# A fused gated cross-attention and ternary feed-forward kernel: operations of the head put in another order, unread products added, one set of norm factors computed in two parts

## The chip, the cores and the metric

The kernel runs on one core of one Trainium2 chip. The metric is the device time of one execution in microseconds (us). Before the change three runs took 377.16, 377.33 and 378.56 us; their median, 377.33 us, is the time that the change is measured against.

## The reference, cut to what matters

`x` and `ctx` are 128 sequences of 64 tokens with 128 features, the mask has 128 by 64 entries, and there are 16 heads of width 8.

```python
x = x + tanh(g_xattn) * attention(layernorm(x), ctx, ctx, mask, Wq, bq, Wk, bk, Wv, bv)
x = x + tanh(g_ffn)   * ffn(layernorm(x), w_up, w_down)

# attention: softmax over the keys of q.k (no scale), masked keys get -1e10 added
# ffn: ternary_linear(gelu(ternary_linear(x, w_up)), w_down)
# ternary_linear: weights to -1, 0 or 1 by half of their mean absolute value;
#                 every row of the input divided by its root mean square
```

The feed-forward part so needs for every token two factors of a layer norm that is followed by a division by the root mean square; the kernel computes them from the variance with powers.

## The kernel before, in words

**Tiles.** Two sequences make a pair, a tile of 128 tokens. Four pairs make a group, and there are 16 groups (`GROUPS`). A group's attention is done in two units of two pairs. All of `X` stays in SBUF, so the attention of all groups runs first, and then the feed-forward part of all groups.

**Stages.** The five engines have programs of their own, each with a head (the first two groups, written out), a function `step(g, parity)` for every group and an `ffn_step(i, parity)` for every group of the second part. `groups` writes the first and last of these out as plain code (there `g` is an `int`) and makes a hardware loop of the rest. All order between engines is by semaphores, written by hand; each engine works in the order of its own program.

**TensorE** (`pe`): `transpose_group` transposes the normalised tokens (L887) and multiplies the context with a mixing matrix that handles the mask (L893). `project` makes queries and keys (L904), `project_v` the values (L912). `key_scores` makes scores from which VectorE takes maxima (L927), `transpose_maxima` turns these (L935), `query_scores` makes the scores again with the maxima subtracted through the matrix `pick` (L948 and L953), and `weighted_values` multiplies probabilities with values (L965). `keep_busy(count)` issues products of the identity with itself whose result nobody reads (L881); `transpose_group` takes a number `fill` of them between its transposes and its context products.

**VectorE** (`dve`): `stats` and `aggregate` (L566, L572) for the layer norm, `masked_means` (L579) for the mixing matrix, `spread_v` (L651), `maxima` (L660), `split_maxima` (L667, L669), `take_maxima` (L675), `normalise` (L681, L684). In its head it fills `exp_all`, the columns with which ScalarE masks the exponentials (eight instructions on L741 and L742), and `pick` (L745), and clears the value buffers `v_b[0]` (L639) and `v_b[1]` (L756). At the end of step 0 it sums the feed-forward weights (L707, L708).

**GpSimd** (`pool`): `layer_norm` (L308, L310, L315, L320), `own_keys` (L333) and `mix_keys` (L347) for the mixing matrix, `key_columns` (L328), `residual` (L353). In the head it clears `qm[1]` and `km[1]` (L365, L366). For the second part `ffn_scalars` computes the factors of a group in five steps (L375 to L383, two of them powers), `ffn_norm` applies them (L392, L395), and `ffn_root` takes the root of the mean square of the hidden layer (L423), which VectorE's `scale` and `finish` (L831 to L851) need for the output of the group.

**SyncE** (`sp`) issues the loads, the spreading of queries and keys within SBUF, and the stores. The head of ScalarE (`act`) and the exponentials (L480) are not touched by the change.

The order in the head of VectorE and GpSimd, around the change:

```python
spread_v(0, 0, 0); spread_v(0, 0, 1)        # dve
exp_all columns (L741, L742); pick (L745)
maxima(0, (0, 1)); stats(2, 0); maxima(0, (2, 3)); split_maxima(0)
aggregate(0); take_maxima(0, 0); masked_means(2, 0); clear v_b[1] (L756); step(0, 0)

layer_norm(0, 0); own_keys(1); layer_norm(1, 1); mix_keys(1, 1)      # pool
clear qm[1], km[1]; key_columns(0, 0); layer_norm(2, 0); mix_keys(2, 0); step(0, 0)
```

In the second part `ffn_step` of GpSimd has the factors of group 14 in step 0 and those of group 15 in step 3, behind `ffn_root` and `ffn_norm` of the step.

Of the kernel before, what the change touches and what calls it, by code (L numbers as in the profile page):

```python
# [38 lines left out]
P = 128  # L39
# [5 lines left out]
def program(nc, x, ctx, mask, g_xattn, g_ffn, Wq, bq, Wk, bk, Wv, bv, w_up, w_down, out):  # L45
# [23 lines left out]
    with ExitStack() as stack:  # L69
# [217 lines left out]
        def _(pool):  # L287
# [24 lines left out]
            def layer_norm(g, parity):  # L312

                norm_factor(g, parity)
                pool.tensor_tensor(ln_c[:, :, :], X[:, bass.ds(g * GP, GP), :],  # L315
                                   ln_mv[parity][:, :, 0:1].to_broadcast([P, GP, P]), ALU.subtract).then_inc(s_centred, 1)
                pool.wait_ge(s_ln, g * LN_STEPS + LN_STEPS)
                pool.wait_ge(s_centred, g + 1)
                need(pool, s_xT_ps, g - 1)
                pool.tensor_tensor(xn[parity][:, :, :], ln_c[:, :, :],  # L320
                                   ln_rs[:, :].unsqueeze(2).to_broadcast([P, GP, P]), ALU.mult).then_inc(s_xn, 1)

            def key_columns(g, parity):

                if isinstance(g, int) and g == 0:
                    pool.wait_ge(s_maskT, 1)
                need(pool, s_prob, (g - 1) * BG)
                pool.tensor_copy(exp_sb[parity][:, :, :], exp_all[:, bass.ds(g * BG, BG), :]).then_inc(s_exps, 1)  # L328
# [6 lines left out]

            def mix_keys(g, parity):

                if isinstance(g, int) and g == 1:
                    pool.wait_ge(s_xn, 2)
                else:  # L340
                    own_keys(g)
                need(pool, s_cT_ps, g - 1)
                pool.wait_ge(s_mix_mean, g + 1)
                pool.wait_ge(s_mix_own, g + 1)
                for b in range(2):
                    rows = slice(S * b, S * b + S)
                    last = pool.tensor_tensor(mix[parity][rows, :, rows], mix_mean[rows, :, :], mix_own[rows, :, :], ALU.add)  # L347
                last.then_inc(s_mix, 1)
                pool.wait_ge(s_mix, g + 1)
# [15 lines left out]
            pool.memset(qm[1][:, :, :, :, :].bitcast(F32), 0.0).then_inc(s_zero[1], 1)  # L365
            pool.memset(km[1][:, :, :, :, :].bitcast(F32), 0.0).then_inc(s_zero[1], 1)  # L366
            key_columns(0, 0)
            layer_norm(2, 0)
            mix_keys(2, 0)

            def ffn_scalars(g, parity):

                base = g * NORM_STEPS
                pool.wait_ge(f_stats, g + 1)
                pool.tensor_tensor(f_root[:, :], f_var[:, :], half_exp[:, :], ALU.pow).then_inc(f_norm, 1)  # L375
                pool.tensor_copy(f_mean[:, bass.ds(g * GP, GP)], f_mv[parity][:, :, 0]).then_inc(f_norm, 1)
                root = f_root[:, :].rearrange("p (t e) -> p t e", e=2)
                pool.wait_ge(f_norm, base + 2)
                pool.tensor_tensor(f_den[:, :], root[:, :, 1], rms_eps[:, :], ALU.mult).then_inc(f_norm, 1)
                pool.wait_ge(f_norm, base + 3)  # L380
                pool.tensor_tensor(f_den[:, :], f_den[:, :], root[:, :, 0], ALU.add).then_inc(f_norm, 1)
                pool.wait_ge(f_norm, base + 4)
                pool.tensor_tensor(f_inv[:, bass.ds(g * GP, GP)], f_den[:, :], minus_one_exp[:, :], ALU.pow).then_inc(f_norm, 1)  # L383

            def ffn_norm(g, parity):
                if isinstance(g, int) and g < 2:
# [38 lines left out]
            def ffn_step(i, parity):  # L425
                if exists(i - 2):
                    ffn_root(i - 2)
                if exists(i + 4):
                    ffn_norm(i + 4, parity)
                if isinstance(i, int) and i == 0:  # L430
                    ffn_scalars(GROUPS - 2, 0)
                if isinstance(i, int) and i == 3:
                    ffn_scalars(GROUPS - 1, 1)

            residual(GROUPS * 2 - 1, 1)
            groups(pool, ffn_step, GROUPS + 2, head=4, tail=6)
# [114 lines left out]
        def _(dve):  # L551
# [17 lines left out]
            def aggregate(parity):  # L569

                for t in range(GP):
                    last = dve.bn_aggr(ln_mv[parity][:, t, :], ln_stats[parity][:, t, :])  # L572
                last.then_inc(s_stats, 1)
# [67 lines left out]
            def spread_v(g, parity, half):  # L641

                dve.wait_ge(s_v_ps, g * 2 + half + 1)
                if isinstance(g, int) and g == 1 and half == 0:
                    dve.wait_ge(s_vzero, 2)
                need(dve, s_pv_ps, g * 4 - 8 + half * 2 + 2)
                at = half * UB * HP * 2 * VC
                bank = ps_s[:, 512:1024] if isinstance(g, int) and g == 0 and half == 1 else ps_s[:, 0:512]
                for c in range(2):
                    rows = slice(64 * c, 64 * c + 64)  # L650
                    last = dve.tensor_tensor(  # L651
                        v_b[parity][rows, at:at + UB * HP * 2 * VC].rearrange("p (b n c e) -> p b n c e", b=UB, n=HP, c=2)[:, :, :, c, :],
                        bank[rows, :].rearrange("p (b n) -> p b n", b=UB)[:, :, 0:HP * VC].rearrange("p b (n e) -> p b n e", n=HP),
                        bv_b[rows, :, :].unsqueeze(1).to_broadcast([64, UB, HP, VC]), ALU.add)
                last.then_inc(s_vb, 1)
# [78 lines left out]
            dve.wait_ge(s_vzero, 1)  # L734
            spread_v(0, 0, 0)
            spread_v(0, 0, 1)
            by_batch = exp_all[:, :, :].rearrange("p (t b) i -> p t b i", b=2)
            for b in range(2):
                for c in range(2):
# [1 line left out]
                    dve.tensor_copy(by_batch[to, :, b, 0], ps_t[rows, 0:PAIRS])  # L741
                    last = dve.tensor_scalar(by_batch[to, :, b, 1], ps_t[rows, PAIRS:2 * PAIRS], NEG, None, ALU.mult)  # L742
            last.then_inc(s_maskT, 1)
            dve.wait_ge(s_setup, 2)
            dve.tensor_copy(pick[:, :, :], pick_c[:, 0:HQ].unsqueeze(2).to_broadcast([P, HQ, S])).then_inc(s_pick, 1)  # L745
            maxima(0, (0, 1))
            stats(2, 0)
            maxima(0, (2, 3))
# [4 lines left out]
            aggregate(0)  # L753
            take_maxima(0, 0)
            masked_means(2, 0)
            dve.memset(v_b[1][:, :], 0.0).then_inc(s_vzero, 1)  # L756

            def step(g, parity):
                more = known(g, 0, GROUPS - 1)
                after = known(g, 1, GROUPS)  # L760
                ahead = known(g, 0, GROUPS - 3)
                u = g * 2

                if after:
                    spread_v(g, parity, 1)
                if ahead:
                    stats(g + 3, 1 - parity)
                    dve.wait_ge(s_bn, g + 4)
                maxima(u + 1, (0, 1))
                if after:  # L770
                    normalise(u - 1, 1, 1)
                maxima(u + 1, (2, 3))
                split_maxima(u + 1)
                if ahead:
                    masked_means(g + 3, 1 - parity)
                    aggregate(1 - parity)
                if isinstance(g, int) and g == GROUPS - 3:
                    ternary_weights()
                if isinstance(g, int) and g == GROUPS - 1:
                    ffn_lo(1, 1)  # L780
                if isinstance(g, int) and g == 1:
                    weight_thresholds()
                take_maxima(u + 1, 1)
                if isinstance(g, int) and g == 1:
                    weights_below()
                normalise(u, 0, 0)


                if more:
                    spread_v(g + 1, 1 - parity, 0)  # L790
                if isinstance(g, int) and g == 0:
                    weight_sums()
                if after:
                    ffn_stats(g - 1)
                    dve.wait_ge(f_bn, g)
                if more:
                    maxima(u + 2, (0, 1))
                normalise(u, 0, 1)
                if more:
                    maxima(u + 2, (2, 3))  # L800
                    split_maxima(u + 2)
                if after:
                    ffn_variance(g - 1, 1 - parity)
                if isinstance(g, int) and g == GROUPS - 2:
                    ffn_lo(0, 0)
                if more:
                    take_maxima(u + 2, 0)
                normalise(u + 1, 1, 0)
# [68 lines left out]
        def _(pe):  # L877
# [167 lines left out]
            def step(g, parity):  # L1045
# [9 lines left out]
                key_scores(g, parity, 1, 1)  # L1055
                if known(g, 1, GROUPS):
                    weighted_values(g - 1, 1 - parity, 1, 1)
                key_scores(g, parity, 1, 2)
                key_scores(g, parity, 1, 3)
                pe.wait_ge(s_prob, g * BG + 2)  # L1060
                if soon:
                    transpose_group(g + 2, parity)
                elif more:
                    transpose_weights(0)
                    transpose_weights(1)
                else:
                    ffn_transpose(1, 1)
# [106 lines left out]
```

## Time and profile before

| quantity | before |
|---|---|
| median of three runs | 377.33 us |
| the profiled execution's own time | 379.76 us |
| its span, first to last instruction | 378.0 us |
| TensorE busy | 364.1 us, 96% of the span |
| VectorE busy | 301.7 us, 80% |
| GpSimd busy | 229.6 us, 61% |
| ScalarE busy | 218.5 us, 58% |
| mean granted clock of TensorE | 0.991 |

The profile is of one execution. Its own time is 2.43 us above the median of the three runs. Busy shares are averages over a head of some 40 us, 16 attention steps and 16 feed-forward steps. A granted clock of 1.00 is 2.4 GHz, one of 0.50 is 1.2 GHz.

### The profile page before, as it was taken

The page shows a single profiled execution, that of the slowest core. Times are in us where ns is not written, and L with a number is a line of the kernel's source. Part 1 is how long each engine was busy: PE and PEld are TensorE (multiplying, and loading weights), DVE is VectorE, ACT ScalarE, POOL GpSimd, SP SyncE. Part 2 cuts the span into 40 slices and gives each one's busy share as a digit, 9 for nine tenths or more (in the row PEclk, how much of TensorE's full clock was granted, in tenths as well). Part 3 has the DMA queues.
Part 4 walks back from the last instruction along what each step waited for, and adds up shares of the span by engine and source line. Part 5 has one row for each costly group of instructions (what it writes and reads, how often), then busy time and mean ns, then how long its engine had stood idle before and what let it go on. Part 6 is the DMA issues. An engine that isn't in the chain of part 4 may idle for free.

```text
span 378.0 us, 16939 instructions
## 1 busy us (share of the span) xinstructions
PE 364.1 (96%) x6668; PEld 312.1 (83%) x6668; DVE 301.7 (80%) x926; ACT 218.5 (58%) x358; POOL 229.6 (61%) x304
## 2 busy tenths in 40 slices
PE   7978999999999999999999999989999999999996
PEld 7856888888888888888888888867798888989895
DVE  6995898898988988889889898788385666657566
ACT  2533656546555665466656754653967557475670
POOL 5758155757658567576585673456777856466243
PEclk9996999999999999999999999999999999999999
DMA  6652132342323322423234202200001011010203
GB/s 178 172 127 67 35 101 54 81 123 49 83 62 83 104 56 69 117 49 84 63 82 105 50 17 51 43 22 2 2 3 57 28 41 44 28 55 28 56 29 86
DMA packets 56503, 24.42 MB, mean 65 GB/s; under 512 B 28752, under 2 KB 54288, under 8 KB 56464
## 3 DMA queue, kind: packets, MB, share of 16 engines
q1 hardware_dynamic: 55072, 23.41, 24.3%
q8 instruction: 28, 0.46, 0.6%
q10 hardware_dynamic: 1392, 0.46, 0.6%
q14 instruction: 11, 0.09, 0.1%
HBM read 11.27 MB, written 4.19 MB: 41 GB/s over the span
## 4 chain that ended last, share of the span: by engine, by line
PE 81%; DVE 6%; issue 2%; POOL 1%; ACT 1%; DVEq 1%; POOLq 0%
PE ps_o L965 17%; PE ps_o L1121 15%; PE ps_s L927 10%; PE ps_q L948 8%; PE ps_q L904 7%; PE ps_q L893 4%; PE ps_s L912 4%; PE ps_q L1135 2%; PE ps_s L984 2%; PE ps_s L985 2%; PE ps_q L984 2%; PE ps_q L985 2%; PE ps_s L935 2%; PE ps_q L953 2%; DVE nmax L660 2%
## 5 line engine op out<-in xcount | busy, mean ns | idle before, releaser
L480 ACT ACTIVATE prob<-ps_q,exp_sb 128x512 f32<-128x512 f32 x128 | 92.5, 774 | 92.3 <-PE ps_q L953 83.8
L660 DVE TENSOR_REDUCE nmax<-ps_s 128x8 f32<-128x512 f32 x128 | 82.3, 685 | 5.6 <-PE ps_s L927 2.5
L965 PE MATMUL ps_o<-v_b,prob 128*64 128x54 f32 x2048 | 80.4, 227 | 0.0
L965 PEld LDWEIGHTS ps_o<-v_b,prob 128*64 128x64 f32 x2048 | 68.1, 139 | 13.0 <-issue 3.4
L1121 PE MATMUL ps_o<-wdT,h 128*128 128x128 f32 x480 | 57.7, 278 | 0.6 <-DVE ctx_in L851 0.6
L1121 PEld LDWEIGHTS ps_o<-wdT,h 128*128 128x128 f32 x480 | 54.9, 192 | 1.1 <-issue 0.6
L353 POOL TENSOR_TENSOR X<-X,attn 128x256 f32 (+1 forms) x32 | 23.3, 729 | 51.8 <-DVE attn L684 51.4
L927 PE MATMUL ps_s<-km,qm 128*128 128x256 f32 x256 | 51.6, 316 | 2.3 <-DVE nmax L660 1.4
L927 PEld LDWEIGHTS ps_s<-km,qm 128*128 128x128 f32 x256 | 35.6, 188 | 17.3 <-DVE v_b L651 7.7
L948 PE MATMUL ps_q<-qm,km 32*64 32x256 f32 x1024 | 43.5, 395 | 1.2 <-DVE nmaxT L675 0.9
L423 POOL TENSOR_TENSOR rt<-mean_sq,half_exp 128x4 f32<-128x4 f32 x16 | 29.0, 1811 | 19.7 <-DVE mean_sq L818 19.6
L538 ACT ACTIVATE prob<-h 128x2048 f32<-128x2048 f32 x16 | 30.7, 1918 | 1.0 <-DVE sq_pair L824 1.0
L651 DVE TENSOR_TENSOR v_b<-ps_s,bv_b 64x288 f32<-64x288 f32 x64 | 29.1, 455 | 2.5 <-issue 1.3
L375 POOL TENSOR_TENSOR f_root<-f_var,half_exp 128x8 f32<-128x8 f32 x16 | 26.4, 1648 | 5.5 <-DVE f_var L701 4.5
L392 POOL TENSOR_TENSOR ln_c<-X,f_mean 128x512 f32<-128x512 f32 (+1 forms) x16 | 16.7, 1042 | 20.3 <-PE ps_q L974 19.9
L490 ACT CAST xh<-ps_q 128x512 fp32r<-128x512 f32 x16 | 9.4, 586 | 30.9 <-PE ps_q L974 30.9
L948 PEld LDWEIGHTS ps_q<-qm,km 32*64 32x64 f32 x1024 | 20.8, 132 | 6.2 <-issue 2.1
L953 PE MATMUL ps_q<-nmaxT,pick 32*64 32x256 bf16 x512 | 24.2, 268 | 0.0
L347 POOL TENSOR_TENSOR mix<-mix_mean,mix_own 64x256 f32<-64x256 f32 x30 | 21.8, 727 | 3.4 <-POOL mix_own L333 2.4
L468 ACT ACTIVATE q<-ps_q,b_c 128x128 f32<-128x128 f32 x64 | 18.3, 369 | 7.4 <-PE ps_q L904 6.6
L912 PE MATMUL ps_s<-wvT,cT 128*64 128x72 f32 x512 | 22.2, 231 | 0.0
L681 DVE RECIPROCAL rden<-ps_o 128x16 f32<-128x16 f32 x64 | 16.3, 254 | 7.3 <-PE ps_o L965 6.9
(139 smaller groups left out, 683.4 us busy)
## 6 DMA issues: line engine op xcount, KB each, us to landing
X<-in_x SPq DMA_DIRECT2D x16, 256.0 KB, 2.9
ctx_in<-in_ctx SPq DMA_DIRECT2D x16, 256.0 KB, 3.2
qm<-q SPq DMA_DIRECT2D x64, 64.0 KB, 2.1
km<-k SPq DMA_DIRECT2D x61, 64.0 KB, 2.0
out<-ctx_in SPq DMA_DIRECT2D x15, 256.0 KB, 2.3
mask_rep<-in_mask_BxS_ik SPq DMA_DIRECT2D x32, 64.0 KB, 3.1
wu_in<-in_L_ffn_w_up SPq DMA_DIRECT2D x1, 256.0 KB, 4.4
wd_in<-in_L_ffn_w_down SPq DMA_DIRECT2D x1, 256.0 KB, 5.0
```

The lines of the kernel that those rows point to most:

```text
L423: pool.tensor_tensor(rt[:, :], mean_sq[:, :], half_exp[:, 0:GP], ALU.pow).then_inc(f_rt, 1)
L480: act.activation(prob[:, b].rearrange("p n s -> p (n s)"), ps_q[:, 512 * b:512 * b + 512], ACT.Exp, scale=cols[:, 0:1], bias=cols[:, 1:2]) ...
L538: act.activation(sq[:, :, :], h[parity][:, :, :], ACT.Square).then_inc(f_sq, 1)
L651: last = dve.tensor_tensor(v_b[parity][rows, at:at + UB * HP * 2 * VC].rearrange("p (b n c e) -> p b n c e", b=UB, n=HP, c=2)[:, :, :, c, ...
L660: dve.tensor_reduce(nmax[:, :, :, a], ps_s[:, 512 * (a % 2):512 * (a % 2) + 512].rearrange("p (h b s) -> p h b s", h=2, b=UB), AX.X, ALU.m ...
L904: last = pe.matmul(ps_m[32 * b:32 * b + 32, TOK * bank + P * a:TOK * bank + P * a + P], w[:, 32 * a:32 * a + 32], src[:, :, b, :], start=T ...
L912: last = pe.matmul(ps_s[64 * c:64 * c + 64, 512 * bank + P * b:512 * bank + P * b + HP * VC], cT[parity][:, half, b, :], wvT[:, c].rearran ...
L927: last = pe.matmul(dst[:, 256 * h:256 * h + 256], qm[parity][:, unit, a, 2 * h:2 * h + 2, :].rearrange("p j s -> p (j s)"), km[parity][:, ...
L948: pe.matmul(ps_q[64 * c:64 * c + 64, 512 * b + 256 * half:512 * b + 256 * half + 256], km[parity][rows, b, unit, a, :].bitcast(F32), qm[pa ...
L953: last = pe.matmul(ps_q[64 * c:64 * c + 64, 512 * b + 256 * half:512 * b + 256 * half + 256], pick[rows, a, :], nmaxT[unit][rows, :], star ...
L965: last = pe.matmul(ps_o[64 * b:64 * b + 64, 512 * pair + 64 * n:512 * pair + 64 * n + VW], prob[:, pair * 2 + b, n, :], v_b[parity][:, at: ...
L1121: last = pe.matmul(dst, h[parity][:, c, P * t:P * t + P], wdT[:, c, :], start=c == 0, stop=c == FC - 1)
```

## The change

VectorE: the filling of `pick` stands in front of the eight instructions of `exp_all`; the clearing of `v_b[1]` moves from the end of the head into step 0, behind `masked_means` and `aggregate` and in front of `take_maxima(1, 1)`. GpSimd: `own_keys(2)` stands in front of `layer_norm(2, 0)`, and `mix_keys(2, 0)` waits in its place for the normalised tokens of group 2. TensorE: three unread products between the second and the third key score of step 0, and three more between transposes and context products of group 2. GpSimd, second part: the first of the five factor steps of group 15 (a power of eight columns) stands at the end of step 2, the other four stay in step 3.

```diff
             def mix_keys(g, parity):
-                if isinstance(g, int) and g == 1:
-                    pool.wait_ge(s_xn, 2)
+                if isinstance(g, int) and g in (1, 2):
+                    pool.wait_ge(s_xn, g + 1)
                 else:
                     own_keys(g)
...
             key_columns(0, 0)
+            own_keys(2)
             layer_norm(2, 0)
             mix_keys(2, 0)

-            def ffn_scalars(g, parity):
-                base = g * NORM_STEPS
+            def ffn_factor_roots(g):
                 pool.wait_ge(f_stats, g + 1)
                 pool.tensor_tensor(f_root[:, :], f_var[:, :], half_exp[:, :], ALU.pow).then_inc(f_norm, 1)
+            def ffn_factors(g, parity):
+                base = g * NORM_STEPS
                 pool.tensor_copy(f_mean[:, bass.ds(g * GP, GP)], f_mv[parity][:, :, 0]).then_inc(f_norm, 1)
...
+            def ffn_scalars(g, parity):
+                ffn_factor_roots(g)
+                ffn_factors(g, parity)
...
                 if isinstance(i, int) and i == 0:
                     ffn_scalars(GROUPS - 2, 0)
+                if isinstance(i, int) and i == 2:
+                    ffn_factor_roots(GROUPS - 1)
                 if isinstance(i, int) and i == 3:
-                    ffn_scalars(GROUPS - 1, 1)
+                    ffn_factors(GROUPS - 1, 1)
...
             spread_v(0, 0, 0)
             spread_v(0, 0, 1)
+            dve.wait_ge(s_setup, 2)
+            dve.tensor_copy(pick[:, :, :], pick_c[:, 0:HQ].unsqueeze(2).to_broadcast([P, HQ, S])).then_inc(s_pick, 1)
             by_batch = exp_all[:, :, :].rearrange("p (t b) i -> p t b i", b=2)
...
             last.then_inc(s_maskT, 1)
-            dve.wait_ge(s_setup, 2)
-            dve.tensor_copy(pick[:, :, :], pick_c[:, 0:HQ].unsqueeze(2).to_broadcast([P, HQ, S])).then_inc(s_pick, 1)
             maxima(0, (0, 1))
...
             masked_means(2, 0)
-            dve.memset(v_b[1][:, :], 0.0).then_inc(s_vzero, 1)
...
                 if ahead:
                     masked_means(g + 3, 1 - parity)
                     aggregate(1 - parity)
+                if isinstance(g, int) and g == 0:
+                    dve.memset(v_b[1][:, :], 0.0).then_inc(s_vzero, 1)
...
                 if known(g, 1, GROUPS):
                     weighted_values(g - 1, 1 - parity, 1, 1)
+                if isinstance(g, int) and g == 0:
+                    keep_busy(3)
                 key_scores(g, parity, 1, 2)
                 key_scores(g, parity, 1, 3)
                 pe.wait_ge(s_prob, g * BG + 2)
                 if soon:
-                    transpose_group(g + 2, parity)
+                    transpose_group(g + 2, parity, 3 if isinstance(g, int) and g == 0 else 0)
```

## Rows read from the trace of the kernel before

**Rows 1.** The page's first part: busy time, share of the span, instructions
```profile
PE 364.1 (96%) x6668; PEld 312.1 (83%) x6668; DVE 301.7 (80%) x926; ACT 218.5 (58%) x358; POOL 229.6 (61%) x304
```

**Rows 2.** Timeline of TensorE, head: start, duration, group; in brackets idle before and releaser
```profile
19.72 0.73 PE L927 MATMUL ps_s<-km,qm 128*128 128x256 f32 x4
...
22.04 1.10 PE L927 MATMUL ps_s<-km,qm 128*128 128x256 f32 x4 [0.57 <-DVE nmax L660]
22.98 1.27 PE L881 MATMUL ps_o<-ident 128*128 128x128 f32 x10
...
28.97 1.10 PE L927 MATMUL ps_s<-km,qm 128*128 128x256 f32 x4 [0.84 <-DVE nmax L660]
...
31.64 2.05 PE L893 MATMUL ps_q<-mix,ctx_in 128*128 128x128 f32 x8 [1.14 <-POOL mix L347]
```

**Rows 3.** Stretch, length, busy PE, PEld, DVE, ACT, POOL; granted clock, DMA share, GB/s
```profile
31.20:37.90 6.70, 6.26 (x74) 5.27 (x82) 2.90 (x12) 0.59 (x1) 5.20 (x8) 0.50 0.34 96
```

**Rows 4.** Timeline of VectorE, head and first step
```profile
18.46 2.80 DVE L745 CAST pick<-pick_c 128x256 bf16<-128x256 f32 x1
21.29 1.29 DVE L660 TENSOR_REDUCE nmax<-ps_s 128x8 f32<-128x512 f32 x2
...
26.40 1.06 DVE L756 MEMSET v_b<- 128x1206 f32 x1 [0.20 <-issue]
...
38.68 0.68 DVE L708 TENSOR_REDUCE w_sum<-wd_in 128x1 f32<-128x512 f32 x1
```

**Rows 5.** Timeline of GpSimd, head
```profile
16.00 1.50 POOL L347 TENSOR_TENSOR mix<-mix_mean,mix_own 64x256 f32<-64x256 f32 x2
17.56 1.81 POOL L365 MEMSET qm<- 128x2048 f32 x1
19.30 1.81 POOL L366 MEMSET km<- 128x2048 f32 x1
...
25.56 0.20 POOL L308 TENSOR_TENSOR ln_ve<-ln_mv,ln_eps 128x4 f32<-128x4 f32 x1 [4.18 <-DVE ln_mv L572]
...
29.22 0.61 POOL L333 TENSOR_TENSOR mix_own<-ident_c,own_all 128x256 f32<-128x256 f32 x1
30.00 1.50 POOL L347 TENSOR_TENSOR mix<-mix_mean,mix_own 64x256 f32<-64x256 f32 x2 [0.17 <-POOL mix_own L333]
```

**Rows 6.** Timelines of GpSimd, VectorE and TensorE, second part
```profile
274.96 0.66 POOL L379 TENSOR_TENSOR f_den<-f_root,rms_eps 128x4 f32<-128x4 f32 x1
...
285.97 1.96 POOL L423 TENSOR_TENSOR rt<-mean_sq,half_exp 128x4 f32<-128x4 f32 x1 [0.54 <-DVE mean_sq L818]
...
292.01 1.64 POOL L375 TENSOR_TENSOR f_root<-f_var,half_exp 128x8 f32<-128x8 f32 x1
...
292.37 1.23 DVE L824 TENSOR_TENSOR sq_pair<-prob 128x1024 f32<-128x1024 f32 x1
...
297.18 0.74 DVE L835 TENSOR_TENSOR rs<-rt_inv,tanh_g 128x4 f32<-128x4 f32 x1
...
299.45 3.81 PE L1121 MATMUL ps_o<-wdT,h 128*128 128x128 f32 x32 [0.57 <-DVE ctx_in L851]
```

**Rows 7.** Timelines of VectorE, then of GpSimd, around 247 us
```profile
246.72 0.75 DVE L667 CAST nmax_hl<-nmax 128x32 bf16<-128x32 f32 x1
...
246.39 1.04 POOL L392 TENSOR_TENSOR ln_c<-X,f_mean 128x512 f32<-128x512 f32 x1
247.51 1.09 POOL L395 TENSOR_TENSOR xn<-ln_c,f_inv 128x512 f32<-128x512 f32 x1
```

**Rows 8.** Chain that ended last, in order of time, 30 to 55 us
```profile
38.75 0.17 PE ps_q L953 x7
...
43.21 0.61 PE ps_o L965 x16
...
46.38 0.17 PE ps_q L953 x7
...
49.39 0.89 PE ps_q L893 x8
```

## The prediction, made before the changed kernel was run

> **What bounds the kernel now.** I read the page's busy shares first: TensorE is busy for 96% of the span [rows 1], so what can be gained lies where it idles or runs slowly. Its timeline of the head shows three kinds of pause that the change is near: 0.57 and 0.84 us in which key scores wait for VectorE's maxima, and 1.14 us in which the context products of group 2 wait for GpSimd's mixing matrix [rows 2]. Next the windows by stretch: from 31.2 to 37.9 us the granted clock is 0.50, the lower of the two levels (1.2 GHz), although TensorE is busy for 6.26 of 6.70 us there [rows 3]. It fell behind the row of pauses. Then the timelines of VectorE and GpSimd, for what ended these waits: the cast that fills `pick` took 2.80 us and ended at 21.26, in front of the first maximum [rows 4], and it ended just behind two clearings on GpSimd that ran without a gap from 17.56 to 21.11 [rows 5]. So it was held by GpSimd, not by its own work. Last the second part: TensorE waits there once, 0.57 us at 299.45, for VectorE's output of a group, which waited for GpSimd [rows 6].
>
> **`pick` first.** It would start at some 16.7 us, beside two additions that end at 17.50, with some 0.06 us to the first clearing [rows 5]. If it is held by the second addition, it ends near 17.6. A cast at 246.72 behaved just so: it lasted 0.75 us, to 247.47, through an addition that ended at 247.43, and was done before the next began at 247.51 [rows 7]. The mask columns then end at 18.7 to 19.3 instead of 18.43; their readers start later than 21 us on GpSimd and behind 25 us on TensorE, so that costs nothing. The first maximum is then bound by the first two of the four score products at 19.72 [rows 2], done near 20.15, and not by the cast: 21.29 becomes 20.2. VectorE's row behind it is unbroken, so maxima, their split and the aggregate all come **1.1 us** earlier, and with them TensorE's transposed maxima and scores, and GpSimd's norm of group 2, which had idled 4.18 us for the aggregate at 25.56 [rows 5]. The bounds are 0 (the cast is held as before) and 1.1.
>
> The Trainium skill (SBUF — State Buffer, Who interferes with whom) says that a cast from SBUF may need ports that GpSimd also uses, and that the one that starts second is blocked until the first has finished. The two casts above agree with it; by it alone the order of issue would decide, and the cast would win against the clearings.
>
> **`own_keys(2)` first.** 0.61 us leaves the line between the norm and the mixing matrix [rows 5] and lies in the 4.18 us of idle time. In its place the matrix waits for GpSimd's own result, some 0.1 us. From the end of the norm (29.26, close to the start at 29.22) to the matrix at 30.00 there were 0.74 us; 0.15 to 0.2 stay, so **0.55 us** goes. The context products move from 31.64 to 29.97.
>
> **`v_b[1]` later.** Its 1.06 us [rows 4] stood in front of the statistics and the maxima of unit 1 and made most of the 0.84 us wait. That wait lies beside GpSimd's line, which ends last, so on its own it gives nothing more, but without it the matrix would find TensorE late. In step 0 the clearing runs from about 30.95 to 32.0 and holds `take_maxima(1)`, wanted at 31.9. The 0.1 us lies beside TensorE's second half of weighted values and the value projection (about 1.1 us); were that cover gone it would cost 0.1, with a late aggregate up to 1.06.
>
> **Six unread products.** Five took 1.27 us [rows 2], so three take 0.76. The first three lie from 26.9 to 27.65, where the next score could start at 27.4: 0.25 us late, made good because the fourth score waits for the next maximum at 28.0 anyway. The other three run from 28.9 to 29.6, before the matrix is there at 29.97. Cost 0, at most 1.5 if all stood in the way.
>
> **The clock.** The pauses of 0.57, 0.84 and 1.14 us shrink to none, none and about 0.4. If the clock then stays at 2.4 GHz, the work from 31.64 to 38.92 (7.28 us) takes what the same work took at that level: 0.89 for the context products and 43.21 to 46.55 for the rest, 4.23 together [rows 8]. That is **3.05 us**, with bounds 0 and 3.05.
>
> **What is late next.** VectorE's weight sums (the second at 38.68, 0.68 us [rows 4]) stand in front of the maxima of the next unit. With TensorE faster they end at about 35.2, the second maximum at 36.55, and the score that needs it could start at 36.28: 0.27 us back.
>
> **The factors in halves.** The power at 292.01 (1.64 us [rows 6]) moves to about 285.4. It is in front of the root that started at 285.97, which ends up to 1.1 us later; VectorE's output of that group then ends near 290.7, and TensorE wants it at 292.2, so that is covered. The four steps left start at 292.0, but now beside VectorE's 1.23 us addition at 292.37; a short step beside such a one took 0.66 at 274.96 [rows 6]. With one or two held, the next root still comes 0.5 us earlier, and VectorE's L835, which took 0.74 because it fell on GpSimd's next subtraction, escapes it. Then TensorE's 0.57 us is gone. If one more is held, all comes as before. Bounds 0 and **0.57**; I take 0.57, as the first steps start before that addition.
>
> **Sum.** 1.1 + 0.55 + 3.05 − 0.27 + 0.57 = 5.0, from the profiled execution's 379.76: 374.8. That execution is 2.43 us above the median of 377.33, and the slow clock alone is 3.05. I take it that the timed runs mostly lacked that fall, and that the changed kernel, in which it is gone, takes the profiled sum in every run: **374.8 us**, 2.5 below the median.
>
> The Trainium skill (TensorE: Matmul & The Clock Gate, What's actually happening) says that the moment of the clock's change differs from run to run of one kernel. No run here shows it; by it, anything from none to all of the 3.05 would come off a timed run.
>
> **Rivals.** (1) The timed runs had the whole fall too, and the profiled one is longer for other causes. Then all 5.0 comes off the median: 372.3. For it: the clock column is all that the trace can show of a run; against it: the 2.43 us, and 378.56 among the three times. (2) Only the waits of the head go, since the clock falls in both kernels or in neither, and the factor steps are held: 377.33 − 1.65 = 375.7. For it: a pause of 0.9 us behind the five unread products and one of 0.6 behind the transposed maxima stay. (3) The unread products stand in the way, because scores and matrix come earlier than I reckon, or the clearing holds `take_maxima`: 1.0 of the 1.65 goes, 376.7. (4) Slower: the cast misses the 0.06 us gap at 17.50 and is held by both clearings as before, to 21.26. Then the eight mask columns (1.7 us) follow it, the first maximum comes at 23.0 instead of 21.29, and all behind it 1.7 us later: 377.33 + 1.7 − 0.55 − 0.57 = 377.9, and with a longer fall of the clock up to 381. It decides as soon as the cast ends behind 19.5. Against it: the cast at 246.72 got in between two instructions 0.08 us apart.
>
> **How the numbers follow.** Forecast 0.40, (1) 0.28, (2) 0.20, (3) 0.07, (4) 0.05. A measurement of this kernel can tell about 0.5%, here 1.89 us, from no change: faster means below 375.4, slower above 379.2. Forecast: 0.33 of its 0.40 is below. (1) all. (2) lies just above; 0.04 of it is below. So faster 0.65; slower 0.03, from (4); the rest, 0.32, the same. The range reaches from 372.0, just under (1), to 376.9, just over (3); left out are (4), and some of (1) should its terms be larger.
>
> **What would show it.** Right: the cast at 16.7 takes under 1 us; the first maximum starts near 20.2; context products of group 2 start near 30.0; no stretch at 0.50 between 28 and 40 us, and the chain from there to the next key scores some 3 us shorter; no wait of L1121 for L851. Wrong: a cast of over 2 us, a clock of 0.50 behind 28 us, L893 waiting for matrix and not shifted by 1.6, unread products behind which a ready score stands, or a new wait of TensorE for VectorE in steps 0 and 1 of more than 0.3 us.

## The result, and the profile after

The changed kernel takes 374.98 us in the median of eight runs (374.60 to 375.14); the kernel before, run beside it, 377.94 (376.38 to 379.69, eight runs). The ratio is 0.9917, with a 95% interval of 0.9892 to 0.9942; the slowest of the eight is faster than the fastest run of before. The profiled execution of after has a span of 372.8 us and a time of 374.6.

The order in which to read the traces is the one of the prediction. First TensorE's timeline of the head, now of the kernel after (start, duration, group; in brackets the idle time before and what ended it):

```profile
19.37 0.74 PE L939 MATMUL ps_s<-km,qm 128*128 128x256 f32 x4
...
21.05 0.73 PE L939 MATMUL ps_s<-km,qm 128*128 128x256 f32 x4
...
26.59 0.83 PE L893 MATMUL ps_o<-ident 128*128 128x128 f32 x6
27.36 1.10 PE L939 MATMUL ps_s<-km,qm 128*128 128x256 f32 x4
28.30 0.60 PE L899 MATMUL ps_q<-ident,xn 128*128 128x128 f32 x4
28.74 0.83 PE L893 MATMUL ps_o<-ident 128*128 128x128 f32 x6
29.61 1.13 PE L905 MATMUL ps_q<-mix,ctx_in 128*128 128x128 f32 x8
```

Against [rows 2] the idle times of 0.57, 0.84 and 1.14 us are gone, and the context products of group 2 (29.61) stand 10.24 us behind the first key scores (19.37) instead of 11.92 (31.64 behind 19.72): 1.68 us less. The first key scores themselves are 0.35 us earlier, in a stretch that the change does not touch (the last section shows why).

VectorE's timeline shows the cast in its new place and the first maxima, the clearing in step 0 and the copy that it is in front of:

```profile
16.24 0.30 DVE L749 CAST pick<-pick_c 128x256 bf16<-128x256 f32 x1
...
19.91 1.29 DVE L671 TENSOR_REDUCE nmax<-ps_s 128x8 f32<-128x512 f32 x2 [1.66 <-PE ps_s L939]
...
30.56 1.06 DVE L788 MEMSET v_b<- 128x1206 f32 x1 [0.20 <-issue]
31.60 0.42 DVE L686 CAST nmaxT<-ps_s 128x256 bf16<-128x256 f32 x1
```

The cast takes 0.30 instead of 2.80 us [rows 4], and VectorE now waits 1.66 us for the scores, where before the first maximum stood behind the cast and the next scores waited for it. Third, GpSimd's timeline beside it:

```profile
15.65 1.50 POOL L347 TENSOR_TENSOR mix<-mix_mean,mix_own 64x256 f32<-64x256 f32 x2
17.21 1.81 POOL L365 MEMSET qm<- 128x2048 f32 x1
18.95 1.81 POOL L366 MEMSET km<- 128x2048 f32 x1
...
26.84 1.04 POOL L320 TENSOR_TENSOR xn<-ln_c,ln_rs 128x512 f32<-128x512 f32 x1
27.95 1.51 POOL L347 TENSOR_TENSOR mix<-mix_mean,mix_own 64x256 f32<-64x256 f32 x2
```

From the end of the norm (27.88) to the mixing matrix (27.95) it is 0.07 us where it was 0.74 [rows 5]. Windows by stretch (stretch, length, busy time of the five rows of engines, granted clock, DMA share, GB/s) show the clock:

```profile
24.00:31.00 7.00, 6.26 (x91) 5.30 (x92) 5.68 (x19) 3.57 (x6) 5.33 (x8) 1.00 0.24 54
31.00:36.00 5.00, 5.00 (x132) 4.16 (x128) 4.70 (x10) 1.95 (x4) 4.64 (x6) 1.00 0.48 134
```

No stretch at 0.50 is left, against [rows 3]. What is late instead is read from the chain that ended last, in order of time:

```profile
28.46 0.44 PE ps_q L899 x4
28.90 0.67 PE ps_o L893 x6
29.57 0.04 issue
29.61 1.13 PE ps_q L905 x8
...
32.17 0.54 PE ps_s L924 x16
...
32.73 0.45 DVE v_b L662
...
33.69 0.69 DVE w_sum L718
34.37 0.59 DVE w_sum L719
...
34.99 1.30 DVE nmax L671 x2
...
36.34 0.51 PE ps_s L939 x2
...
44.91 0.89 PE ps_q L905 x8
```

Two things are to be seen. The second group of unread products is on the chain: the matrix is ready at 29.46 (27.95 and 1.51), the products end at 29.57. It costs next to nothing: in the kernel before the context products started 0.14 us behind the end of the matrix [rows 2, rows 5], here they start 0.15 behind it. And VectorE's weight sums are on it, in front of the maxima. From the context products of group 2 to those of group 3 (29.61 to 44.91) it is 15.30 us, against 17.75 before (31.64 [rows 2] to 49.39 [rows 8]): 2.45 less.

Second part: timelines of GpSimd, VectorE and TensorE around the down projection that waited.

```profile
288.01 1.11 POOL L385 TENSOR_TENSOR f_den<-f_den,f_root 128x4 f32<-128x4 f32 x1
289.20 1.45 POOL L387 TENSOR_TENSOR f_inv<-f_den,minus_one_exp 128x4 f32<-128x4 f32 x1
290.63 1.00 POOL L432 TENSOR_TENSOR rt<-mean_sq,half_exp 128x4 f32<-128x4 f32 x1
...
292.07 0.16 DVE L847 TENSOR_TENSOR rs<-rt_inv,tanh_g 128x4 f32<-128x4 f32 x1
...
287.64 3.84 PE L1135 MATMUL ps_o<-wdT,h 128*128 128x128 f32 x32
...
294.27 1.94 PE L1135 MATMUL ps_o<-wdT,h 128*128 128x128 f32 x15
```

Two short steps are held beside VectorE's addition (1.11 us where the same step took 0.20 in the trace before, 1.45 where it took 1.01), the scale step escapes the subtraction (0.16 instead of 0.74 [rows 6]), and the down projection starts without a wait. The spans differ by 5.2 us: 0.35 in front of the first key scores, 1.68 up to the context products of group 2, 2.45 from there to group 3, 0.65 at the down projection, and less than 0.1 elsewhere.

### The profile page after: what moved, and what is told of

Read it like the earlier page. It is cut to its first block, busy times and chain, and to the rows that moved or that the text cites. A ratio compares the mean times of both kernels' runs of the same rounds, so it can differ in the third digit from the quotient of the medians.

```text
span 372.8 us, 16964 instructions
## 1 busy us (share of the span) xinstructions
PE 360.6 (97%) x6680; PEld 309.4 (83%) x6680; DVE 299.2 (80%) x926; ACT 218.5 (59%) x358; POOL 229.9 (62%) x304
## 4 chain that ended last, share of the span: by engine, by line
PE 84%; DVE 10%; issue 3%; ACT 1%; DVEq 1%
PE ps_o L977 17%; PE ps_o L1135 15%; PE ps_s L939 10%; PE ps_q L916 8%; PE ps_q L960 7%; PE ps_q L905 4%; PE ps_s L924 4%; DVE nmax L671 3%; PE ps_q L1149 2%; PE ps_s L996 2%; PE ps_s L997 2%; PE ps_s L947 2%; PE ps_q L996 2%; PE ps_q L997 2%; PE ps_q L965 2%
## 5 line engine op out<-in xcount | busy, mean ns | idle before, releaser
L977 PE MATMUL ps_o<-v_b,prob 128*64 128x54 f32 x2048 | 79.5, 226 | 0.0
L977 PEld LDWEIGHTS ps_o<-v_b,prob 128*64 128x64 f32 x2048 | 67.3, 137 | 12.9 <-issue 2.9
L432 POOL TENSOR_TENSOR rt<-mean_sq,half_exp 128x4 f32<-128x4 f32 x16 | 28.0, 1752 | 18.4 <-DVE mean_sq L830 18.2
```

The source lines that it names most:

```text
L432: pool.tensor_tensor(rt[:, :], mean_sq[:, :], half_exp[:, 0:GP], ALU.pow).then_inc(f_rt, 1)
L977: last = pe.matmul(ps_o[64 * b:64 * b + 64, 512 * pair + 64 * n:512 * pair + 64 * n + VW], prob[:, pair * 2 + b, n, :], v_b[parity][:, at: ...
```

## The experiments

Each run lists its own mean granted clock, so that executions of one kernel can be told apart. Beside the experiments stood 72 executions of the kernel before:

| clock of the execution | count | times, us |
|---|---|---|
| 0.998 or more | 11 | 375.97 to 376.40 |
| 0.998 or more | 22 | 376.97 to 377.83 |
| 0.998 or more | 2 | 378.26, 379.06 |
| 0.994 to 0.995 | 13 | 377.06 to 377.91 |
| 0.994 to 0.995 | 9 | 378.71 to 379.10 |
| 0.991 or less | 9 | 378.59 to 379.17 |
| 0.991 or less | 6 | 379.57 to 379.93 |

At the full clock alone there are two levels some 1.1 us apart, and two executions above both that nothing here explains; a lower mean clock adds to both levels. At 0.991 or less the same two levels stand again, 2.5 us higher (medians of 378.76 and 379.76 against 376.24 and 377.31). The profiled execution of before, at 0.991 and 379.76 us, is one of the longest kind. The mean clock tells how much of an execution ran at the lower clock, not where; only a profiled execution shows where. The experiments had to explain both the levels and the clock.

**The unread products taken away, and alone.**

```diff
-                if isinstance(g, int) and g == 0:
-                    keep_busy(3)
...
-                    transpose_group(g + 2, parity, 3 if isinstance(g, int) and g == 0 else 0)
+                    transpose_group(g + 2, parity)
```

> The changed kernel without its six unread products. My theory (the products keep the clock at 2.4 GHz in two pauses, and cost nothing): in some executions the granted clock falls to 0.50 behind 28 us, the times spread over more than 1 us, median 375.2 to 377. Rival 1 (the other edits alone shortened the pauses enough): 374.8 to 375.2, spread under 0.6 us, no stretch at 0.50. Rival 2 (the products hold back ready work): 374.3 to 374.7.

Median 375.24 us (12 runs), 0.9947 of before (0.9916 to 0.9979). Eight runs are at 374.86 to 375.30 and a clock of 0.998 or more, one at 377.02 and full clock; three are at 0.995 or 0.991 with 376.75, 378.49 and 379.14. The profiled execution is the one of 377.02. In it the weights were loaded late (TensorE idled 2.12 us for them, up to 7.69), the cast began behind the start of the first clearing (18.61) and was held by it, and two of the three pauses are there, but shorter:

```profile
18.98 1.58 DVE L749 CAST pick<-pick_c 128x256 bf16<-128x256 f32 x1
...
29.77 1.10 PE L939 MATMUL ps_s<-km,qm 128*128 128x256 f32 x4 [0.62 <-DVE nmax L671]
...
32.02 1.13 PE L905 MATMUL ps_q<-mix,ctx_in 128*128 128x128 f32 x8 [0.71 <-POOL mix L347]
```

So the products cost nothing that shows. The other edits make the pauses shorter, not none, and without the products the clock is lower in three of twelve executions, against none of the eight so far with them; that alone is too few to tell the two apart.

The reverse, with the same lines put into the kernel before:

> The kernel before with the six unread products and nothing else. My theory (the spread of the kernel before, 376.4 to 379.7, comes from the clock's fall in the head): no stretch at 0.50 between 28 and 40 us, times within 0.7 us of each other, median 376.3 to 376.9, about the fastest runs of the kernel before. Rival 1 (the spread has another cause, the fall costs the same in every run): spread still over 2 us. Rival 2 (products alone stand in front of ready scores): median 377.9 or more.

Median 377.37 (12 runs), 0.9975 of before (0.9956 to 0.9994). All twelve are at a clock of 0.999 or more, where 37 of the 72 of before are below 0.998. But the times still have the two levels, three at 376.39 to 376.64 and nine at 377.25 to 377.92: my expectation of one level was wrong. The profiled execution, at 377.34, is on the upper level, and in it the cast was held. That cast, the window of its trace that answers to [rows 3], and the chain:

```profile
18.37 2.96 DVE L745 CAST pick<-pick_c 128x256 bf16<-128x256 f32 x1
```

```profile
31.00:40.00 9.00, 8.43 (x190) 6.97 (x192) 7.38 (x20) 3.68 (x6) 6.79 (x10) 1.00 0.28 76
```

```profile
31.71 1.13 PE ps_q L893 x8
...
35.79 0.69 DVE w_sum L707
...
47.01 0.89 PE ps_q L893 x8
```

The context products start where they did (31.71, 31.64 before) and the way to group 3 takes 15.30 us, as in the changed kernel. So in the kernel before the products shorten no wait in front of group 2; they hold the clock, and that is worth 2.45 us in an execution in which it fell as in the profiled one.

**The cast back.**

```diff
             spread_v(0, 0, 1)
-            dve.wait_ge(s_setup, 2)
-            dve.tensor_copy(pick[:, :, :], ...).then_inc(s_pick, 1)
...
             last.then_inc(s_maskT, 1)
+            dve.wait_ge(s_setup, 2)
+            dve.tensor_copy(pick[:, :, :], ...).then_inc(s_pick, 1)
```

> The changed kernel with the cast that fills pick behind the mask columns again. My theory (GpSimd's two clearings hold the cast, and the whole head is later by that): the cast takes about 2.8 us at 18.1 us, the first maximum starts 1.0 us later, median 376.0 to 376.3 with the clock still at 1.00. Rival (the head has slack behind the first maxima, so the cast's place hardly counts): under 375.3.

Median 375.97 (8 runs), 0.9936 of before (0.9912 to 0.9960), all at 0.998 or more: six at 375.95 to 376.50, two at 374.88 and 375.08. The profiled one is that of 374.88. Its timelines of VectorE and GpSimd show why it is on the lower level; I had expected a cast of 2.8 us:

```profile
18.20 1.20 DVE L756 CAST pick<-pick_c 128x256 bf16<-128x256 f32 x1
...
17.46 1.80 POOL L365 MEMSET qm<- 128x2048 f32 x1
19.20 1.96 POOL L366 MEMSET km<- 128x2048 f32 x1
```

The cast got in between the clearings, at the end of the first, and it is the second clearing that is longer (1.96). In the traces of the kernel before and of the one with the products alone it waited for both. So the two levels go with whether the cast gets in between the clearings.

**The clearings moved out of the cast's way, in the kernel before.**

```diff
+            key_columns(0, 0)
             pool.memset(qm[1][:, :, :, :, :].bitcast(F32), 0.0).then_inc(s_zero[1], 1)
             pool.memset(km[1][:, :, :, :, :].bitcast(F32), 0.0).then_inc(s_zero[1], 1)
-            key_columns(0, 0)
```

> The kernel before with GpSimd's copy of the mask columns in front of its two clearings, so that these start behind 18.6 us, when the cast that fills pick has begun; VectorE's order is that of before. My theory (the cast took 2.8 us because GpSimd's clearings held it): the cast takes 0.2 to 0.5 us, the first maximum starts near 20.2, and of the two levels of the kernel before at a clock of 0.998 or more (376.1 to 376.4 and 377.1 to 377.4) only the lower is left; median of the runs at full clock 376.0 to 376.4. Rival (the cast is slow by itself, or what is behind it sets the head): it still takes over 2 us, or the runs at full clock still show 377.1 to 377.4.

```profile
18.34 0.29 DVE L745 CAST pick<-pick_c 128x256 bf16<-128x256 f32 x1
20.29 1.29 DVE L660 TENSOR_REDUCE nmax<-ps_s 128x8 f32<-128x512 f32 x2 [1.67 <-PE ps_s L927]
...
18.62 1.80 POOL L366 MEMSET qm<- 128x2048 f32 x1
```

At the same place as before the cast takes 0.29 us and the first maximum starts at 20.29 instead of 21.29. The five runs at full clock lie at 376.04 to 376.53, and none at the upper level. Median 377.11 (12 runs), 0.9972 of before (0.9950 to 0.9995), because the pauses are there as before and seven of the twelve have a clock of 0.995 or less. So what held the cast was GpSimd's clearings, not its own work, and the upper level goes with it.

**`own_keys(2)` back.**

```diff
-                if isinstance(g, int) and g in (1, 2):
-                    pool.wait_ge(s_xn, g + 1)
+                if isinstance(g, int) and g == 1:
+                    pool.wait_ge(s_xn, 2)
...
-            own_keys(2)
             layer_norm(2, 0)
```

> The changed kernel with own_keys(2) behind the norm of group 2 again. My theory: the mixing matrix, and with it the context products, come 0.55 us later, median 375.5 to 375.6. Rival (the three unread products in front of the context products, and the fourth key score, end as late as the matrix): 374.9 to 375.2.

Median 375.94 (12 runs), 0.9966 of before (0.9941 to 0.9991). Six runs are at 375.40 to 375.79, 0.3 to 0.7 above the 375.07 of the changed kernel: the expected 0.55. The other six are longer: four at full clock, 376.08 to 377.31, and two at a clock of 0.995, 378.37 and 378.57. The profiled one (378.37) shows one cause:

```profile
18.04 3.33 DVE L748 CAST pick<-pick_c 128x256 bf16<-128x256 f32 x1
...
16.10 1.51 POOL L347 TENSOR_TENSOR mix<-mix_mean,mix_own 64x256 f32<-64x256 f32 x2
17.66 1.81 POOL L365 MEMSET qm<- 128x2048 f32 x1
19.41 1.80 POOL L366 MEMSET km<- 128x2048 f32 x1
```

In this execution the granted clock was 0.50 from 9.0 to 12.2 us, far in front of the pauses that the products fill, the values came late, and the cast started at 18.04, behind the gap. It waited for both clearings, the mask columns behind it, and TensorE waited 1.8 us for the first maximum. This is rival (4) of the prediction, and a milder form of it stood in the trace without the products (1.58 us, one clearing). The order of the cast and the clearings is that of the changed kernel, so it could happen there too. What made the four at full clock longer no trace shows.

**The clearing of `v_b[1]` back.**

```diff
             masked_means(2, 0)
+            dve.memset(v_b[1][:, :], 0.0).then_inc(s_vzero, 1)
...
-                if isinstance(g, int) and g == 0:
-                    dve.memset(v_b[1][:, :], 0.0).then_inc(s_vzero, 1)
```

> The changed kernel with the clearing of the second value buffer at the end of the head again. My theory (it lies beside GpSimd's line, of which TensorE needs the end): the maxima of unit 1 start 0.2 to 0.3 us later and the median is 375.0 to 375.3. Rival (its whole 1.06 us stands on the path): 375.8 to 376.1.

Median 375.14 (12 runs), 0.9947 of before (0.9918 to 0.9977): as expected, at most 0.2 above the changed kernel. In its trace a key score waits 0.18 us for the maxima of unit 1 again, but the context products of group 2 stand 10.26 us behind the first key scores, 0.02 more than in the changed kernel. Two of its runs, at 378.47 and 378.93, have a clock of 0.991 and 0.990 although the products are in it; where the clock fell in these two is not known, as neither is the profiled one.

**The factors back in one.**

```diff
-                if isinstance(i, int) and i == 2:
-                    ffn_factor_roots(GROUPS - 1)
                 if isinstance(i, int) and i == 3:
-                    ffn_factors(GROUPS - 1, 1)
+                    ffn_scalars(GROUPS - 1, 1)
```

> The changed kernel with the five factor steps of group 15 together in step 3 again. My theory: TensorE's wait for the output of a group (0.57 us in front of a down projection) is back, median 375.5 to 375.6. Rival (the second part has slack behind that wait, or VectorE beside GpSimd decides): 374.9 to 375.2.

```profile
288.17 3.84 PE L1133 MATMUL ps_o<-wdT,h 128*128 128x128 f32 x32
...
295.45 1.80 PE L1133 MATMUL ps_o<-wdT,h 128*128 128x128 f32 x14 [0.57 <-DVE ctx_in L861]
```

Median 375.90 (7 runs), 0.9936 of before (0.9912 to 0.9960). The wait is back; from one down projection to the next it is 7.28 us instead of 6.63, 0.65 more. The medians differ by 0.8 to 0.9; the other 0.2 is not explained.

**The products doubled.**

```diff
-                    keep_busy(3)
+                    keep_busy(6)
...
-                    transpose_group(g + 2, parity, 3 if isinstance(g, int) and g == 0 else 0)
+                    transpose_group(g + 2, parity, 6 if isinstance(g, int) and g == 0 else 0)
```

> The changed kernel with six instead of three unread products in each of the two pauses. My theory (three just fit, so three more stand in front of ready work): the second group alone puts its 0.7 us in front of context products that are ready, median 375.6 to 376.1, clock 0.998 or more in all executions. Rival (there is slack behind, at the maxima): under 375.3.

Median 375.65 (10 runs), 0.9951 of before (0.9933 to 0.9970); nine of ten at 375.46 to 375.88, one at a clock of 0.994 and 376.81. Three more products in each pause cost some 0.6 us, and in the trace the context products of group 2 stand 10.80 us behind the first key scores instead of 10.24. Three just fit.

**What is late next.** First the two weight sums moved in front of the first maxima of the head.

```diff
             last.then_inc(s_maskT, 1)
+            weight_sums()
             maxima(0, (0, 1))
...
-                if isinstance(g, int) and g == 0:
-                    weight_sums()
```

> The changed kernel with VectorE's two sums of the feed-forward weights in front of the first maxima of the head, where the changed kernel's VectorE idles 1.66 us, instead of in step 0. My theory (these sums are what is late next): the second pair of key scores of step 0 waits no longer for the maxima, 0.25 to 0.3 us less, median 374.65 to 374.75. Rival (the sums are hidden, or delay the first maxima): 375.0 or more.

Median 374.89 (8 runs), 0.9921 of before (0.9895 to 0.9947), but in two levels: four at 374.45 to 374.73 and four at 375.05 to 375.24. In the profiled one (375.13) the cast was held by GpSimd's second addition and took 0.81 us, and the sums then pushed the first maximum. So they went apart, each into idle time of its own (`weight_sum_up` and `weight_sum_down` are the two halves of `weight_sums`), and the clearings went behind the mask columns as above:

```diff
+            key_columns(0, 0)
             pool.memset(qm[1][:, :, :, :, :].bitcast(F32), 0.0).then_inc(s_zero[1], 1)
             pool.memset(km[1][:, :, :, :, :].bitcast(F32), 0.0).then_inc(s_zero[1], 1)
-            key_columns(0, 0)
...
+                if isinstance(g, int) and g == 0:
+                    weight_sum_up()
                 maxima(u + 1, (0, 1))
...
-                if isinstance(g, int) and g == 0:
-                    weight_sums()
...
                     split_maxima(u + 2)
+                if isinstance(g, int) and g == 0:
+                    weight_sum_down()
```

> The changed kernel with two things put elsewhere: GpSimd's copy of the mask columns in front of its two clearings, so that the cast can be held by them no more, and VectorE's two weight sums apart, one in front of the first maxima of step 0 (1.02 us idle there in the changed kernel), one behind the split of the last maxima of step 0 (1.18 us idle). My theory: the wait for the maxima behind the sums goes, 0.25 to 0.3 us, in every execution: median 374.6 to 374.75, one level instead of the two (374.5 and 375.1) of the sums in the head. Rival (the sums fill idle time that was needed, or the later clearings delay the spreading of group 1): 375.0 or more.

```profile
29.99 1.13 PE ps_q L910 x8
...
44.91 0.89 PE ps_q L910 x8
```

Median 374.69 (6 runs, 374.47 to 374.96), 0.9921 of before (0.9899 to 0.9943), the fastest version. By the chain, group 2 to group 3 takes 14.92 us instead of 15.30: the sums cost 0.38. The changed kernel once more, beside it:

> The changed kernel once more, unaltered, for more executions with their clocks. My theory (with the pauses filled the clock does not fall in the head, and the cast gets in ahead of the clearings): every execution at a clock of 0.998 or more, median 374.9 to 375.1, spread under 0.7 us. Rival (the eight executions so far were lucky; the fall and the held cast stay possible): one or more of some ten at a clock of 0.995 or less or above 376 us.

Median 375.07 (6 runs, 374.81 to 375.36), 0.9931 of before (0.9910 to 0.9953), all at a clock of 0.999 or more. With the first eight that makes 14 executions, none with a lower clock and none above 375.4. The seven other versions that keep the products had a clock of 0.995 or less in 5 of 63 executions, the kernel before in 37 of 72. So with the products lower clocks are rare, but not gone, and the one of the five that was profiled had its fall in front of the pauses.

## Why the prediction was right, and which of its steps missed

The sum and its sign held: 374.8 forecast, 374.98 measured. Not all that it was made of did. Of the 5.2 us between the two profiled executions 0.35 lie in front of all that the change touches, and come from a late load, which is chance. The touched stretches give 1.68 + 2.45 + 0.65 = 4.78 us, where the forecast had 5.0; taken from 379.76 they leave 374.98.

- **The head, 1.1 + 0.55 = 1.65.** The trace has 1.68: the first maximum starts 0.54 us behind the first key scores instead of 1.57, and the matrix 0.07 behind the norm instead of 0.74. The parts alone: the cast 1.0 between its two levels, `own_keys` 0.3 to 0.7. The price was right, its constancy was not: the forecast said that the clearings run without a gap and hold the cast. By their times, the cast had got in in 11 of the 33 executions of before that lie on the two levels at full clock, and there its term is nothing. In its new place the cast was to be held by GpSimd's second addition; in the trace above it was done in 0.30 us, but when the changed kernel was run once more it took 0.85, up to the end of that addition, and got in ahead of the clearings as forecast.
- **The clearing of `v_b[1]`, nothing alone.** At most 0.2.
- **The unread products, cost 0.** Right to 0.1 us, but not by the cover named. They were to end 0.37 us ahead of the matrix and end 0.11 us behind it. The maxima of unit 1, with the fourth key score behind them (27.96 in the chain), came later against the norm than I had reckoned. What saved the term was the 0.15 us that pass from the end of the matrix to the products that read it.
- **The clock, 3.05, less 0.27 for the weight sums: 2.78 net.** Measured 2.45 net, with 0.38 for the sums, so 2.83 for the clock. Both terms were somewhat off. The 0.38 is also more than the 0.3 us of new wait for VectorE that the prediction had named as a sign of being wrong.
- **The factors, 0.57.** 0.65 in the trace; the steps were held as described, and the scale step escaped.
- **From the profiled execution to the median.** This is the step that failed in part. I took it that the timed runs mostly lacked the fall. Of the 72 executions 35 lacked it, 22 had a lower clock of 0.994 to 0.995 and 15 one of 0.991 or less. What carried the forecast was its other half: the changed kernel ran near the profiled sum in all of its 14 executions, with no lower clock and no time on a second level. That the clock changes at other moments in other executions, which no run had shown then, the fall from 9.0 us on with `own_keys` back shows now.
- **Rival (4), the cast behind the gap.** It was given 0.05. No time of the 14 executions of the changed kernel shows it, but it is real, as the profile of the kernel with `own_keys` back shows. Rival (3) had the products or the clearing in the way; without the products the median was 375.24, with the clearing back 375.14, so neither was. Rival (1) needed the full fall in the median and did not hold; rival (2) needed the factors held and the clock as before, neither was so.

The Trainium skill (SBUF — State Buffer, Who interferes with whom) says that the later of the two is blocked until the first has finished. The casts of 1.20 and 1.58 us agree with it. Those of 2.80, 2.96 and 3.33 us do not, though the prediction took the first of them to agree: they started during the first clearing and waited for the second as well, which began behind them. The measurement decides: a wait may last over two instructions of GpSimd.

## What to carry to other kernels

When executions of one kernel spread, look at each execution's clock and at the operations that two engines can hold against each other, before a single profile is taken for the rule; here a table of 72 times shows both as levels. A change that makes such a chance rarer (a cast that may or may not get in, a clock that may or may not fall) is worth its average, not the price seen in one trace. Before filling pauses with unread products, shorten the pauses; then put in as many as fit, as three more in each of the two cost 0.6 us here.

## What the runs showed of the hardware

A VectorE cast from SBUF took 0.29 us where no clearing of GpSimd ran in front of it. Where it began during the first of two clearings it took 1.20 and 1.58 us when it got in behind that one, and 2.80, 2.96 and 3.33 us when it waited for both. Which of the two happens differs from execution to execution of the same kernel, if the two levels of the times are read so.

TensorE's first products in the head differ too, in work that the change does not touch: four unread products that started at 7.12 us took 2.07 us in the trace of before, the same four at 6.80 took 1.16 in that of after. The granted clock reads 1.00 there in both, so the rows do not show why. The 0.35 us by which the first key scores came earlier are not from this, but from a load. VectorE's line in the trace of before, then in that of after:

```profile
8.46 0.45 DVE L579 SCALAR_TENSOR_TENSOR mix_mean<-mask_rep,mean_all 128x256 f32<-128x256 int32 x1 [0.87 <-DMA mask_rep<-in_mask_BxS_ik]
```

```profile
7.29 0.42 DVE L590 SCALAR_TENSOR_TENSOR mix_mean<-mask_rep,mean_all 128x256 f32<-128x256 int32 x1
```

Before, VectorE waited 0.87 us for the mask, and its first mixing matrix ended at 10.23 instead of 9.88 us. TensorE's first context products started 0.15 us behind it in both, at 10.38 and 10.03.

A mean clock below 0.998 came in about half of the executions of the kernel before, and in the two that were profiled with 0.991 (the one of before and the one with the clearings moved) the granted clock fell to 0.50 within the pause of 1.14 us, behind one of 0.84; the second of the two has no pause of 0.57. What decides whether it falls is not settled here.
